# Softmax denominators in one transformer layer: row sums on ScalarE and a log-sum-exp row instead of ones products

### What does this kernel compute?

```python
q = (hidden_states @ Wq).reshape(B, S, NUM_HEADS, D).transpose(0, 2, 1, 3)   # 16 heads of 32
k = (hidden_states @ Wk).reshape(B, S, KV_HEADS, D).transpose(0, 2, 1, 3)    # 4 key-value heads
v = (hidden_states @ Wv).reshape(B, S, KV_HEADS, D).transpose(0, 2, 1, 3)
...
scores = jnp.einsum('bhqd,bhkd->bhqk', q, k) * (1.0 / math.sqrt(D))
...
scores = jnp.where((j > i)[None, None], -jnp.inf, scores)
w = jax.nn.softmax(scores, axis=-1)
out = jnp.einsum('bhqk,bhkd->bhqd', w, v)
out = out.transpose(0, 2, 1, 3).reshape(B, S, H)
return out @ Wo
```

### Which lines change?

- The mask and the query projection change sign, so `score` gives negated scores and the row "maximum" becomes a minimum of them, `neg_max`. The masked scores are written to a new tile `masked` in SBUF, of two slots, instead of back into PSUM.
- New on ScalarE: for each head `row_sum` takes exp(-masked + neg_max) in place, in two activations (128x128 and 128x256), with the sum along the row in `den`. A slot of `masked` is written again only when the row sum two heads earlier is done.
- After the 16th head ScalarE takes the logarithm of `den` (`log_sums`) and VectorE subtracts `neg_max` (`log_sum_exp`); this log-sum-exp is transposed and moved into the contraction rows. `exps` then gives probabilities that are already normalised, with scale -1.
- `values` has no ones products; the reciprocals and the multiplication on VectorE are gone, and `o_hi` and `o_lo` read PSUM.
- In ScalarE's order the row sums stand among the squares and copies of the feed-forward part; one activation table set is loaded at the start.

```diff
         q_stack = sb("q_stack", [P, TT, GROUP, KV, P], F32R)
         k_stack = sb("k_stack", [P, KV, S], F32R)
         v_tok = sb("v_tok", [P, TT, KD])
-        row_max = sb("row_max", [P, TT, HEADS])
-        m_rows_h = sb("m_rows_h", [TT * HEADS, P], F32R)
-        m_rows_l = sb("m_rows_l", [TT * HEADS, P], F32R)
-        rden = sb("rden", [P, S])
-        o_t = sb("o_t", [P, 2, S])
+        neg_max = sb("neg_max", [P, TT, HEADS])
+        masked = sb("masked", [P, 2, P + S])
+        den = sb("den", [P, TT, HEADS])
+        lse = sb("lse", [P, TT, HEADS])
+        m_rows_h, m_rows_l = (masked[0:TT * HEADS, i, 0:P].bitcast(F32R) for i in range(2))
         ot_h, ot_l = (q[:, :, :, :].rearrange("p t c q -> p (t c q)").rearrange("p (c s) -> p c s", c=KV)
                       for q in (q_h, q_l))
...
                 nc.scalar.copy(v_tok[:, :, :],
                                ps_vec[:, 2, :].rearrange("p (t n) -> p t n", t=TT)[:, :, KD:2 * KD]).then_inc(v_ready, 1)
+            def row_sum(b, n):
+                g, c = heads[n]
+                col = KV * g + c
+                after(act, max_ready, b, HEADS, n + 1)
+                for t, part in ((0, masked[:, n % 2, 0:P]), (1, masked[:, n % 2, P:P + S])):
+                    mm = nc.scalar.activation(part, part, ACT.Exp, bias=neg_max[:, t, col:col + 1], scale=-1.0,
+                                              accum_out=den[:, t, col:col + 1])
+                mm.then_inc(den_ready, 1)
+            def log_sums(b):
+                after(act, den_ready, b, HEADS, HEADS)
+                nc.scalar.activation(den[:, :, :], den[:, :, :], ACT.Ln).then_inc(ln_ready, 1)
             def m_hi(b):
                 after(act, mt_done, b, 1, 1)
-                nc.scalar.mul(m_rows_h[:, :], ps_vec[0:TT * HEADS, 0, 0:P], -1.0).then_inc(mh_ready, 1)
+                nc.scalar.copy(m_rows_h[:, :], ps_vec[0:TT * HEADS, 0, 0:P]).then_inc(mh_ready, 1)
             def exps(b, c):
...
                     square(f, 0, 0)
                     square(f, 0, 1)
                     square(f, 1, 1)
+                if b is not None:
+                    for i in range(4):
+                        row_sum(b, i)
+                if f is not None:
                     square(f, 1, 0)
+                if b is not None:
+                    row_sum(b, 4)
+                    row_sum(b, 5)
+                if f is not None:
                     ut_hi(f, 0, 0)
+                if b is not None:
+                    row_sum(b, 6)
+                if f is not None:
                     ut_hi(f, 0, 1)
-                if n is not None:
-                    h0_out(n)
+                if b is not None:
+                    row_sum(b, 7)
+                if n is not None:
+                    h0_out(n, 0)
+                if b is not None:
+                    for i in range(8, 12):
+                        row_sum(b, i)
+                if n is not None:
+                    h0_out(n, 1)
+                if b is not None:
+                    for i in range(12, HEADS):
+                        row_sum(b, i)
+                    log_sums(b)
                 if f is not None:
                     ut_hi(f, 1, 0)
                 if b is not None:
...
                     split(5)
+            nc.scalar.preload_act_table_set("natural_log_exp_and_others")
             act.wait_ge(small_in, 32)
             act.wait_ge(const_dve, 1)
...
                 col = KV * g + c
                 after_apart(dve, s_done, b, HEADS, n + 1)
-                nc.vector.tensor_tensor_reduce(out=ps_pair[:, n % 2, 0:P], in0=ps_pair[:, n % 2, 0:P], in1=mask[:, P:S],
-                                               scale=1.0, scalar=-LARGEST, op0=ALU.add, op1=ALU.max,
-                                               accum_out=row_max[:, 0, col:col + 1])
-                nc.vector.tensor_tensor_reduce(out=ps_pair[:, n % 2, S:2 * S], in0=ps_pair[:, n % 2, S:2 * S], in1=mask[:, :],
-                                               scale=1.0, scalar=-LARGEST, op0=ALU.add, op1=ALU.max,
-                                               accum_out=row_max[:, 1, col:col + 1]).then_inc(max_ready, 1)
+                after_apart(dve, den_ready, b, HEADS, n - 1)
+                nc.vector.tensor_tensor_reduce(out=masked[:, n % 2, 0:P], in0=ps_pair[:, n % 2, 0:P], in1=mask[:, P:S],
+                                               scale=1.0, scalar=LARGEST, op0=ALU.add, op1=ALU.min,
+                                               accum_out=neg_max[:, 0, col:col + 1])
+                nc.vector.tensor_tensor_reduce(out=masked[:, n % 2, P:P + S], in0=ps_pair[:, n % 2, S:2 * S],
+                                               in1=mask[:, :], scale=1.0, scalar=LARGEST, op0=ALU.add, op1=ALU.min,
+                                               accum_out=neg_max[:, 1, col:col + 1]).then_inc(max_ready, 1)
+            def log_sum_exp(b):
+                after(dve, ln_ready, b, 1, 1)
+                nc.vector.tensor_tensor(lse[:, :, :], den[:, :, :], neg_max[:, :, :],
+                                        ALU.subtract).then_inc(lse_ready, 1)
             def m_lo(b):
                 after(dve, mh_ready, b, 1, 1)
-                nc.vector.scalar_tensor_tensor(out=m_rows_l[:, :], in0=ps_vec[0:TT * HEADS, 0, 0:P], scalar=-1.0,
-                                               in1=m_rows_h[:, :].bitcast(F32), op0=ALU.mult,
-                                               op1=ALU.subtract).then_inc(ml_ready, 1)
-            def normalise(b, c):
-                od = ps_vec[:, 2 - c % 2, :]
-                after(dve, pv_done, b, KV, c + 1)
-                after(dve, o_ready, b, KV, c)
-                nc.vector.reciprocal(rden[:, :], od[:, S:2 * S]).then_inc(rden_ready, 1)
-                if c > 0:
-                    o_lo(b, c - 1)
-                after(dve, otl_ready, b, KV, c - 1)
-                after(dve, rden_ready, b, KV, c + 1)
-                nc.vector.tensor_tensor(o_t[:, c % 2, :], od[:, 0:S], rden[:, :], ALU.mult).then_inc(o_ready, 1)
+                nc.vector.tensor_tensor(m_rows_l[:, :], ps_vec[0:TT * HEADS, 0, 0:P], m_rows_h[:, :].bitcast(F32),
+                                        ALU.subtract).then_inc(ml_ready, 1)
             def o_lo(b, c):
                 after(dve, oth_ready, b, KV, c + 1)
-                nc.vector.tensor_tensor(ot_l[:, c, :], o_t[:, c % 2, :], ot_h[:, c, :].bitcast(F32),
+                nc.vector.tensor_tensor(ot_l[:, c, :], ps_vec[:, 2 - c % 2, 0:S], ot_h[:, c, :].bitcast(F32),
                                         ALU.subtract).then_inc(otl_ready, 1)
             def residual(b, t):
...
                 if b is not None:
                     for i in range(12, HEADS):
                         maximum(b, i)
+                    log_sum_exp(b)
                 if f is not None:
                     ut_lo(f, 1, 0)
                 if b is not None:
...
                     norm_stats(n)
                     e_scale(n)
                 if b is not None:
-                    normalise(b, 0)
-                    normalise(b, 1)
+                    o_lo(b, 0)
                 if n is not None:
                     e2_lo(n)
                 if b is not None:
-                    normalise(b, 2)
-                    normalise(b, 3)
-                    o_lo(b, KV - 1)
+                    for c in range(1, KV):
+                        o_lo(b, c)
                 if f is None:
                     split(4)
                 if b is not None:
...
                 mm.then_inc(s_done, 1)
             def max_turn(b, n):
-                after(pe, max_ready, b, HEADS, HEADS)
+                after(pe, lse_ready, b, 1, 1)
                 if n is not None:
                     after(pe, h0_ready, n, TT, TT)
-                nc.tensor.transpose(ps_vec[0:TT * HEADS, 0, 0:P], row_max[:, :, :].rearrange("p t h -> p (t h)"),
+                nc.tensor.transpose(ps_vec[0:TT * HEADS, 0, 0:P], lse[:, :, :].rearrange("p t h -> p (t h)"),
                                     ident[:, :]).then_inc(mt_done, 1)
             def scores_t(b, f, n, c):
...
                         after(pe, routed_ready, f, TT, TT)
                 elif c > 1:
-                    after(pe, o_ready, b, KV, c - 1)
+                    after(pe, otl_ready, b, KV, c - 1)
                 od = ps_vec[:, 2 - c % 2, :]
-                for what in range(2):
-                    for t in range(TT):
-                        for g in range(GROUP):
-                            rows = slice(HD * g, HD * (g + 1))
-                            lhs = v_tok[:, t, HD * c:HD * (c + 1)] if what == 0 else ones[:, :]
-                            rhs = prob0[:, c % 2, g, :] if t == 0 else prob1[:, c % 2, g, :]
-                            mm = nc.tensor.matmul(od[rows, what * S + t * P:(what + 1) * S], lhs, rhs,
-                                                  start=(t == 0), stop=(t == 1), tile_position=(0, HD * g))
+                for t in range(TT):
```

(46 more changed lines are left out.)

### What did one profiled run look like?

How to read it: one execution, slowest core, us unless ns; L and a number is a source line. 1 busy time by engine, 2 the same in 40 slices (tenths; PEclk the granted TensorE clock), 3 DMA queues, 4 the chain that set the end, 5 groups by cost and what they waited for, 6 DMA issues and landing times.

```text
span 1005.5 us, 18480 instructions
## 1 busy us (share of the span) xinstructions
PE 944.2 (94%) x6164; PEld 702.5 (70%) x6164; DVE 737.1 (73%) x1942; ACT 326.1 (32%) x603; POOL 183.7 (18%) x226
## 2 busy tenths in 40 slices
PE   4578999999999999999999999999999999999997
PEld 1447777676777767677776767777676777767666
DVE  3578878677786867778686777868677786867663
ACT  1363242433224243322424333252433315242311
POOL 2011211122111122211112221111222111122011
PEclk9678999999999999999999999999999999999999
DMA  5442113030210303021030302103030210303000
GB/s 166 98 157 64 28 24 81 6 89 15 64 37 17 85 4 89 15 62 38 15 86 6 89 15 59 41 12 84 10 89 15 57 43 10 82 15 90 13 11 21
DMA packets 36449, 50.28 MB, mean 50 GB/s; under 512 B 8032, under 2 KB 16224, under 8 KB 36428
## 3 DMA queue, kind: packets, MB, share of 16 engines
q1 hardware_dynamic: 35340, 48.70, 19.4%
q0 software_dynamic: 1088, 1.31, 0.7%
HBM read 9.60 MB, written 8.39 MB: 18 GB/s over the span
## 4 chain that ended last, share of the span: by engine, by line
PE 70%; DVE 16%; POOL 5%; issue 5%; ACT 2%; SPq 1%; DMA 1%; POOLq 0%; DVEq 0%; ACTq 0%
PE ps_acc L1138 15%; PE ps_vec L1094 11%; PE ps_vec L1046 8%; PE ps_pair L1058 6%; PE ps_acc L1107 6%; PE ps_pair L986 5%; PE ps_pair L1009 3%; DVE shared_a L718 3%; DVE v_sum L763 3%; PE ps_vec L917 3%; POOL shared_a L429 3%; DVE stats L712 2%; PE ps_turn L1072 2%; DVE shared_b L710 2%; POOL rstd L417 2%
## 5 line engine op out<-in xcount | busy, mean ns | idle before, releaser
L692 DVE RECIPROCAL rden<-ps_vec 128x256 f32<-128x256 f32 x64 | 112.5, 1757 | 74.5 <-PE ps_vec L1046 71.0
L986 PE MATMUL ps_pair<-k_stack,q_stack 96*128 96x256 f32 x512 | 111.5, 307 | 12.9 <-DVE row_max L677 6.6
L986 PEld LDWEIGHTS ps_pair<-k_stack,q_stack 96*128 96x128 f32 x512 | 89.2, 196 | 46.0 <-DVE row_max L677 24.4
L429 POOL TENSOR_TENSOR shared_a<-route,v_sum 128x1024 f32<-128x1024 f32 x32 | 61.9, 1934 | 316.9 <-DVE v_sum L763 316.9
L677 DVE CUSTOM_DVE_ANT_0 ps_pair<-ps_pair,mask 128x256 f32<-128x256 f32 x256 | 118.9, 464 | 0.0
L1138 PE MATMUL ps_acc<-bt_h,ut_h 128*128 128x512 f32 x256 | 107.4, 420 | 0.1
L515 ACT ACTIVATE prob<-ps_pair,mask 128x512 f32<-128x512 f32 x128 | 81.2, 684 | 81.1 <-PE ps_pair L1012 80.4
L1094 PE MATMUL ps_vec<-at_h,xt_h 128*128 128x512 f32 x256 | 105.9, 414 | 1.2 <-DVE xt_l L723 1.2
L1094 PE MATMUL ps_vec<-at_l,xt_h 128*128 128x512 f32 x256 | 102.0, 398 | 0.0
L1094 PE MATMUL ps_vec<-at_h,xt_l 128*128 128x512 f32 x256 | 101.8, 398 | 0.0
L1138 PE MATMUL ps_acc<-bt_l,ut_h 128*128 128x512 f32 x256 | 101.1, 395 | 0.0
(11 more groups left out here) (155 smaller groups left out, 2047.3 us busy)
## 6 DMA issues: line engine op xcount, KB each, us to landing
q_stack<-q_h SPq DMA_DIRECT2D x128, 128.0 KB, 2.4
q_stack<-q_l SPq DMA_DIRECT2D x64, 128.0 KB, 2.4
out<-shared_a SPq DMA_DIRECT2D x32, 256.0 KB, 2.0
k_stack<-k_h SPq DMA_DIRECT2D x128, 32.0 KB, 1.9
shared_a<-a_t SPq DMA_DIRECT2D x2, 1024.0 KB, 5.2
k_stack<-k_l SPq DMA_DIRECT2D x64, 32.0 KB, 1.9
shared_a<-b_t SPq DMA_DIRECT2D x2, 1024.0 KB, 5.2
shared_b<-w_q SPq DMA_DIRECT2D x1, 1024.0 KB, 5.5
```

Source lines behind the costliest of these rows:

```text
L429: nc.gpsimd.tensor_tensor(u[:, :].rearrange("p (a r) -> p a r", r=R), route[:, :].unsqueeze(2).broadcast_to([P, NA, R]), v_sum[:, :].unsqu ...
L692: nc.vector.reciprocal(rden[:, :], od[:, S:2 * S]).then_inc(rden_ready, 1)
L986: mm = nc.tensor.matmul(ps_pair[:, n % 2, t * S:(t + 1) * S], q_stack[0:QSTACK, t, g, c, :], k_stack[0:QSTACK, c, :], start=True, stop=True)
```

### What were the times without the change?

| | |
|---|---|
| median of 3 runs | 1006.28 us (1004.37 to 1007.37) |
| span of the profiled execution | 1005.5 us, on the one core |
| TensorE matmul busy | 944.2 us (94%) |
| VectorE busy | 737.1 us (73%) |
| ScalarE busy | 326.1 us (32%) |
| GpSimd busy | 183.7 us (18%) |
| mean granted TensorE clock | 0.981 of full speed |
| chain that ended last | TensorE 70%, VectorE 16%, GpSimd 5%, issue 5%, ScalarE 2% |

### What did the forecast say?

The prediction took TensorE, busy 94% of the span, to bound the kernel. Per block -2.0 + 1.8 + 0.8 = +0.6 us, about +9 us over 15 full blocks, gave 1015 us, range 990 to 1040.

### What happened to the run time?

The kernel now needs 5.7% more time.

The changed kernel takes 1062.9 us (median of 4 runs, 1061.78 to 1064.53) against 1006.36 us before: ratio 1.0567, 95% interval 1.0551 to 1.0584. It is slower by 56.5 us, and beyond the range of the prediction.

A forecast was written before the change was run, and what follows sets the result against it.

The forecast's parts named there:

- The gain from the removed products: Value products on TensorE: removing the ones products takes off 2.8 us per block, of which 2.0 us were counted as gained.
- ScalarE would set the pace there: Key-value groups: three exponentials and a copy, about 2.3 us on ScalarE, outlast TensorE's work, falling from about 2.6 to 1.9.
- 0.8 us a head: Row sums on ScalarE: 0.27 plus 0.41 us for 128 plus 256 columns, with partly overlapped accumulator reads, per head.
- That costs another 0.8 us: Earlier in each block: row sums hold up copies of routed rows, thus VectorE and the spread on GpSimd; +0.8 us.
- about 1.8 us in which TensorE stands still: After the last row maximum: late row sums, a logarithm and a subtraction precede the transpose of row statistics; +1.8 us per block.
- slower, 0.60: Whole kernel: chance 0.60 that the change makes it slower, against faster 0.28 and within 0.3% 0.12.

### Why was the prediction wrong?

The main cause of the measured +56.5 us is the row sums on ScalarE: without them, all else unchanged, the kernel took 985.4 us, 21.0 us less than before. With them it took 1062.9 us. Without those of the last four heads alone it took 1009.7 us, so 53.2 of the 77.5 us come from them: they hold up the log-sum-exp, and TensorE stands still about 2 us a block before it can transpose it. Half of that, 26.9 us, is TensorE's lower clock behind this wait and not the wait itself: eight useless matmuls in the wait, with all else kept, brought the time down to 1036.0 us.

By the same split, per block (the total divided by the 15 full blocks; of the 1.8 us forecast for the standstill 0.6 us is counted here as logarithm and subtraction, which is what lies between the start of the logarithm and the transpose in the trace of after):

| term | predicted | measured |
|---|---|---|
| products removed, less logarithm and subtraction | -2.0 + 0.6 | -1.4 (-21.0 us) |
| first twelve row sums | +0.8 | +1.6 (+24.3 us) |
| last four row sums, standstill | +1.2 | +1.8 (+26.3 us) |
| clock behind the standstill | none | +1.8 (+26.9 us) |
| sum | +0.6 (+9 us) | +3.8 (+56.5 us) |

- **The gain from the removed products was right in size, by luck.** Forecast were 2.0 us of the 2.8 us a block, since ScalarE would set the pace there, less about 0.6 us for the new logarithm and subtraction. The kernel without row sums gained 21.0 us, 1.4 us a block. The reason given for the shortfall was not the one in the trace. TensorE's work per group was misread: the groups started about 2.8 us apart before and 2.2 us apart after, not 2.6 and 1.9. ScalarE's three exponentials and a copy take about 2.2 us there too, and TensorE waits for no exponential ahead of its value products. It waits once a block, 0.8 us (12.8 us in all), ahead of the last group, because ScalarE made the copy that lets a PSUM bank be written again after three exponentials that did not need it: an order and not a pace. That 2.8 less 0.8 gives the forecast 2.0 is a coincidence. With the copy moved ahead of the exponentials the changed kernel took 1046.8 us, 16.1 us less, of which 5.7 us lie behind the transpose, where the clock was low for a shorter time.
- **A row sum was mis-sized a little.** I took 0.8 us a head from rows of other activations; starts are 0.89 to 0.96 us apart. The 128-column activation takes 396 ns (270 estimated), the 256-column one 494 ns (410 estimated), and each of the two reads of the accumulator 187 ns (140 assumed). The page "ScalarE: Activation LUTs" of the Trainium skill, section "What ACT_TABLE_LOAD costs", gives about 280 ns plus 0.833 ns per column for an activation whose bias is a column of a tile; by it the two would be an estimated 387 and 493 ns. The trace agrees (396 and 494).
- **The cost early in the block was half of the real one.** "That costs another 0.8 us" became 1.6 us. From the transposes of x to the second sum of routed rows on VectorE it took 22.4 us before, 22.7 us without row sums and 24.2 us with them, because VectorE waited for slots and for copies that stood behind the sums. No one arrangement explains it: with four slots instead of two the kernel was only 4.3 us faster, and with the copies ahead of the sums not faster at all. Both at once was not run, and ScalarE is busy 14.8 of the 24.2 us, so whether its load or its order sets this cost stays open.
- **The step that failed most is "about 1.8 us in which TensorE stands still".** The standstill itself was sized fairly (33.4 us in 16 blocks, 2.1 us each). It was priced by its length alone. Behind it the granted clock reads 0.50, 1.2 GHz instead of 2.4, for about 3 to 7 us, and the work between the transpose and the next scores takes 5.5 to 6.9 us instead of 4.3 to 4.8. The useless matmuls that filled the wait kept the clock at 1.00 and this work at 4.3 us, and made the kernel 26.9 us faster. Before the change TensorE did not wait at this place, but for 0.8 us in the first block; the rows of before show a clock of 1.00 in every stretch of 20 us from 100 to 1000 us, so none of its rows had the term. The readings of 0.59 to 0.88 between 20 and 100 us, where TensorE had waited up to 4.6 us at a time for VectorE and for DMA, were the hint that I passed over.

The direction was right (slower, 0.60), the size was not: +9 us forecast, +56.5 us measured. The 26.9 us of the clock alone carry the forecast of 1015 us to 1042, beyond the end of the range at 1040; the sums early in the block (24.3 us where 12 were forecast) and the longer standstill (26.3 us where 18 were) do the rest.

### What carries over to other kernels?

When work moves from a saturated TensorE to an engine with spare time, ask what the last piece of that work releases: here an engine at 51% load made TensorE wait 2 us once a block, at the one place where all 16 heads had to be complete. Price such a wait twice, by its length and by the slower clock that may follow it, and look in the trace of before at what the clock did after its own waits. Matmuls that nobody needs, placed in such a wait, can pay: here they bought 1.8 us a block.

### What was unexpected of the hardware?

- Behind a standstill of TensorE of about 2.0 us, once in 62 us (one from 619.6 to 621.6 us), the granted clock fell to 0.50 for about 3 to 7 us in each of the 15 blocks of the changed kernel. With two copies of ScalarE moved ahead of four row sums the same wait of 2.02 us stood in the blocks, and the clock fell in 8 of the 15. The cause of the difference stays open.
- Useless matmuls shortened the run: with 120 of them, eight in each wait, it took 1036.0 us instead of 1062.9.
- The exponentials of 512 columns became faster, 595 ns instead of 684, when their bias became a constant instead of a column of a tile: 0.08 to 0.09 us in each of 192. Their scale and the table set changed with it, and no run takes them apart.
